# A three-stage transformer block on one core: latents and first rotations merged into one stretch, the second feed-forward stage begun inside the last attention unit, norm-chain temporaries moved to PSUM

### What does this kernel compute?

```python
x = x + 0.5 * ffn(layernorm(x))          # f1
x = x + attn(layernorm(x))               # attn normalizes again inside
x = x + 0.5 * ffn(layernorm(x))          # f2, the same weights as f1

def ffn(x):                              # 8 experts of width 128, all of them computed
    w = routing_weights(x, Wr, temp)     # sigmoid, zone mask, two best as fallback, normalized
    gate, up = einsum('btd,edi->beti', x, Wg), einsum('btd,edi->beti', x, Wu)
    e_out = einsum('beti,eid->betd', silu(gate) * up, Wd)
    return einsum('bte,betd->btd', w, e_out)

def attn(x):                             # 16 heads of 64, sequence of 1024, 4 sequences
    h = layernorm(x) * ln_scale + ln_bias
    c_q, c_kv = h @ w_down_q.T, h @ w_down_kv.T      # latents of 64
    q, k, v = heads(c_q @ w_up_q.T), heads(c_kv @ w_up_k.T), heads(c_kv @ w_up_v.T)
    q, k = rope(q), rope(k)
    return softmax(q @ k.T / 8) @ v @ w_out.T + x
```

### What does the change do?

Latents and prologue become one stretch: each engine's order of work in it is a string of letters (`pe_start`, `dve_start`, `act_start`, `pool_start`), so that rotations and maxima stand between the chunks of latents. In it the 32 residual updates go from DVE to ACT, and the low halves of four rotated chunks from DVE to POOL; `yn` and `h32` take other buffers, and transposes have one PSUM bank instead of two. The start of f2 (`late`) is spread over the last three units of attention: statistics in units 61 and 62, the norm chain, the transposes, the router and the routing in unit 63; the f2 buffers now lie behind those that attention still reads. The norm chains keep their temporaries in PSUM (`in_psum`; the one in the prologue in SBUF), take several groups of eight columns in one chain where they can, and start with reductions instead of sums. The routing chain keeps its temporaries in PSUM too.

```diff
-        stat6 = sb("stat6", [P, 2, TB, 6])
-        mean, var, m_sum, m_dif, v_sum = (sb(n, [P, 2, TB]) for n in ("mean", "var", "mean_sum", "mean_dif", "var_sum"))
+        stat6 = sb("stat6", [P, GT, 6])
+        m_dif = sb("mean_dif", [P, GT])
...
+        in_sbuf = sb("chain_temporaries", [P, 8, GT])
+        in_psum = ps[:, 4, 0:8 * GT].rearrange("p (c n) -> p c n", c=8)
...
+            for n in range(3):
+                link(lambda: nc.vector.tensor_tensor(tmp, minus_half, root, ALU.mult))
+                link(lambda: nc.vector.tensor_tensor(tmp, tmp, root, ALU.mult))
+                link(lambda n=n: nc.vector.scalar_tensor_tensor(result if n == 2 else root, tmp, 1.5, root, ALU.add, ALU.mult))
...
+            ms, vs, md_, m_, var_, v_e, m_h, tm = (home[:, c, at_g] for c in range(8))
+            m_e = stat6[:, at_g, 1]
...
+            do(lambda: nc.vector.tensor_reduce(ms, stat6[:, at_g, 1:5:3], AX.X, ALU.add))
+            do(lambda: nc.vector.tensor_reduce(vs, stat6[:, at_g, 2:6:3], AX.X, ALU.add), 2)
+            do(lambda: nc.vector.scalar_tensor_tensor(md, m_e, 2.0, ms, ALU.mult, ALU.subtract), 2)
+            do(lambda: nc.vector.scalar_tensor_tensor(md_, m_e, 2.0, ms, ALU.mult, ALU.subtract), 3)
+            do(lambda: nc.vector.tensor_scalar(m_, ms, 0.5, None, ALU.mult), 4)
+            do(lambda: nc.vector.scalar_tensor_tensor(md, md_, 0.25, md, ALU.mult, ALU.mult), 2)
+            do(lambda: nc.vector.scalar_tensor_tensor(var_, vs, 1.0 / D, md, ALU.mult, ALU.add))
+            do(lambda: nc.vector.tensor_scalar(v_e, var_, EPS, None, ALU.add))
+            inverse_root(do, v_e, m_h, rt, tm, rt)
...
+            def temporaries(p):
+
+                bank, small = (6, ps[:, 7, 256:256 + 3 * TB]) if p == 0 and not first else (5, ps[:, 4, 8 * GT:8 * GT + 3 * TB])
+                parts = ps[:, bank, :].rearrange("p (c n) -> p c n", n=TB * E)
+                return (parts[:, 0:2, :], parts[:, 2:4, :], *(parts[:, c, :].rearrange("p (t e) -> p t e", e=E) for c in range(4, 8)),
+                        *(small[:, TB * c:TB * c + TB] for c in range(3)))
...
+                start = [lambda: transpose(0, 0), lambda: transpose(0, 1), lambda: router(0), lambda: weight_rows(0, 0),
+                         lambda: weight_rows(0, 1), lambda: gate_up(0, 0, 0), lambda: gate_up(1, 0, 1), lambda: pe.wait_ge(s_wt, 2)]
+                return start, [lambda: pe.sem_inc(s_dn, 2), lambda: turns(turn)]
...
+                return start + [tanhs, lambda: rows(0, 0), lambda: rows(0, 1)], [lambda: silu(0, 0, 0), lambda: turns(turn)]
...
+                        jobs = [(route(t + 1), {k: 8 for k in range(7, 11)})]
+                        if t == 0:
+                            jobs.append((norm(v, *((3, 2) if first else (4, 1)), s_ch, norm_at[0], s_rstd, in_psum)[0],
+                                         {0: 4, 2: 4, 3: 4, 4: 4, 5: 4, 11: 5, 12: 5, 13: 5, 14: 5}))
...
+                    if first and t >= 2:
+
+
+                        parts, an_at[0] = norm(v, *((1, 2) if t == 2 else (3, 1)), s_an, an_at[0], s_ann, in_psum, True)
...
+                if not first:
+                    parts, norm_at[0] = norm(v, 1, 3, s_ch, 0, s_rstd, ps[:, 6, 0:8 * GT].rearrange("p (c n) -> p c n", c=8))
+                    return parts + [lambda: lo(0, 0), lambda: lo(0, 1), lambda: logits(0)] + route(0), [rest]
...
-                for q in range(NQ + 1):
-                    some_norm(6)
-                    if q < NQ:
-                        v.wait_ge(s_yn, q + 1)
-                        for n in range(4 * q, 4 * q + 4):
-                            nc.vector.tensor_scalar(xs[:, n, :], xs[:, n, :], rstd_1[:, TB + n:TB + n + 1], nmr[:, TB + n:TB + n + 1],
-                                                    ALU.mult, ALU.add).then_inc(s_yr, 1)
-                            some_norm(1)
...
+        yn = p32_even[:, 0, :].rearrange("p (s j d) -> p s j d", s=2, j=4)
+        h32 = p32_even[:, 1, :].rearrange("p (s n) -> p s n", s=2)
...
-        before = [letters[c].pop(0) for c in "rrrrrrrrrraaaaaarraaaaaarraaaambbbbbbbbbb"]
+        pe_start = "tlrtrlrtrrrrrlrtrrrlttlaaaaaalaataaaaatrblbaarblabmbbbSbbb"
+        dve_start = "NNlrrlrrNrrrrrrrlNlraaaalaaaaaaaaalrbbaalrbabmlbbbbbb"
+        act_start = "nnfhxnfhncfcxcnnfchhfxnfxchxhncffhxxxh"
+        pool_start = "ssossoososssoooossososoos"
+        before = [letters[c].pop(0) for c in pe_start if c in letters]
...
+        sync, tensor, scalar, gpsimd, vector = ffn("f2", ra_at)
+        LATE_PE, LATE_ACT = {7: 2, 8: 1, 14: 1}, {6: 2, 7: 1, 8: 1, 9: 1, 14: 1}
+        EARLY_DVE = {s: 1 for s in range(4, 16)}
+        LATE_DVE = {1: 4, 2: 14, 3: 2, 6: 1, 8: 1, 9: 4, 10: 6, 11: 4, 12: 2, 13: 4, 14: 7}
...
+                        if c < 7:
+                            pe.wait_ge(s_llo, 3 * half_ + kind_ + 1)
...
+                def transposes(q):
+                    pe.wait_ge(s_yn, q + 1)
+                    if q >= 1:
+                        pe.wait_ge(s_h32, q)
+                    for j in range(4):
+                        last = nc.tensor.transpose(ps[:, 0, P * j:P * j + P], yn[:, q % 2, j, :], ident[:])
+                    last.then_inc(s_yT, 1)
+
+                def latents(q):
+                    pe.wait_ge(s_h32, q + 1)
+                    if q >= 2:
+                        pe.wait_ge(s_llo, 3 * (q - 1))
+                    for k in range(2):
+                        nc.tensor.matmul(ps[:, 2 + 2 * k + q % 2, :], wdn[:, k].rearrange("p r n -> p (r n)"), h32[:, q % 2, :],
+                                         start=True, stop=True).then_inc(s_lat, 1)
+                    if q >= 1:
+                        pe.wait_ge(s_llo, 3 * q)
+                    for j in range(4):
+                        last = nc.tensor.matmul(ps[:, 1, DH * j:DH * j + DH], h32[:, q % 2, P * j:P * j + P], wdn[:, 1, 0, :],
+                                                start=(j == 0), stop=True, skip_group_check=True)
+                    last.then_inc(s_lat, 1)
...
+                        if left == 0 and s in LATE_PE:
+                            pe.wait_ge(s_mr, n)
+                            for _ in range(LATE_PE[s]):
+                                late.pop(0)()
...
+                for part in late:
+                    part()
                 for m, item in enumerate(after):
                     misc(item, UNITS, 0, n + m, (n + m) % 2, [n + 1, n + 2])
+                for part in second:
+                    part()
...
-                        if n % 2 == 1 and 3 <= n < 11:
-
-                            c = (n - 3) // 2
-                            v.wait_ge(s_rh, c + 1)
-                            b_, h_ = buffer_of(c)
-                            nc.vector.tensor_tensor(r_lo[:, b_, :, h_], rc[:, c % 2], r_hi[:, b_, :, h_], ALU.subtract).then_inc(s_rl, 2)
+                    norm_parts = norm(v, B, 1, s_an, an_at[0], s_ann, in_sbuf, True)[0]
+                    todo, ql = list(before), 0
+                    for c in dve_start:
+                        if c == "N":
+                            for part in norm_parts[:11]:
+                                part()
+                            del norm_parts[:11]
+                        elif c == "l":
+                            latents_low(ql)
+                            ql += 1
+                        else:
+                            n = len(before) - len(todo)
+                            misc(todo.pop(0), 0, 0, n, n % 2)
+                    assert not todo and ql == NQ and not norm_parts
 
...
+                        if left < 3:
+                            if left == 0 and s == 2:
+                                v.wait_ge(s_mr, n)
+                            for _ in range(min((LATE_DVE, EARLY_DVE, EARLY_DVE)[left].get(s, 0), len(late))):
+                                late.pop(0)()
...
+                def residual(q):
+                    act.wait_ge(s_yn, q + 1)
+                    for n in range(4 * q, 4 * q + 4):
+                        nc.scalar.activation(xs[:, n, :], xs[:, n, :], ACT.Identity, scale=rstd_1[:, TB + n:TB + n + 1],
+                                             bias=nmr[:, TB + n:TB + n + 1]).then_inc(s_yr, 1)
...
-                    for c in range(6):
-                        rot_hi(c)
+                    done = dict.fromkeys("nxfhc", 0)
+                    for c in act_start:
+                        {"n": normed, "x": residual, "f": affine, "h": latents_high, "c": rot_hi}[c](done[c])
+                        done[c] += 1
+                    assert [done[c] for c in "nxfhc"] == [NQ, NQ, NQ, NQ, 6]
...
-                    for c in range(6):
-                        for i in range(2):
-                            rot_sum(c, i)
-                        if c >= 4:
-                            for i in range(2):
-                                rot_lo(c, i)
-                    rot_sum(6, 0)
+                    done = dict.fromkeys("so", 0)
+                    for c in pool_start:
```

(241 more changed lines are left out.)

609 lines of the change are left out of this document (199 added, 410 removed).

### What does the profiler show before the change?

How to read it: one execution, slowest core, us unless ns; L and a number is a source line. 1 busy time by engine, 2 the same in 40 slices (tenths; PEclk the granted TensorE clock), 3 DMA queues, 4 the chain that set the end, 5 groups by cost and what they waited for, 6 DMA issues and landing times. The chain is left out here.

```text
span 1672.9 us, 47969 instructions
## 1 busy us (share of the span) xinstructions
PE 1560.3 (93%) x19008; PEld 1024.6 (61%) x19008; DVE 1464.2 (88%) x3079; ACT 1215.7 (73%) x1679; POOL 1297.8 (78%) x904
## 2 busy tenths in 40 slices
PE   3899884999999999999999999999999999957999
PEld 2566640566666666666666666666666666635666
DVE  4788887899999999999999999999999998746663
ACT  3333261788888888888888888988888888843442
POOL 1454505799999999999999999999999997723555
PEclk9999985999999999999999999999999999968999
DMA  5333302021111112211111112112111211002333
GB/s 169 95 102 99 104 1 76 12 68 40 40 44 45 49 31 57 51 40 40 49 49 31 50 43 56 40 40 59 30 49 35 64 40 40 2 1 96 116 121 126
DMA packets 65629, 96.17 MB, mean 57 GB/s; under 512 B 11776, under 2 KB 24064, under 8 KB 65152
## 3 DMA queue, kind: packets, MB, share of 16 engines
q1 hardware_dynamic: 62320, 92.18, 20.1%
q10 hardware_dynamic: 3088, 0.92, 0.2%
HBM read 40.24 MB, written 2.36 MB: 25 GB/s over the span
## 5 line engine op out<-in xcount | busy, mean ns | idle before, releaser
L1208 POOL TENSOR_TENSOR area<-area 128x1024 f16<-128x1024 f32 (+1 forms) x512 | 833.8, 1647 | 82.9 <-ACT area L1171 75.8
L1076 DVE TENSOR_REDUCE area<-ps 128x1 f32<-128x512 f32 x1024 | 665.4, 685 | 16.6 <-PE ps L963 12.9
L1169 ACT ACTIVATE area<-ps 128x1024 f16<-128x1024 f32 x512 | 525.6, 1027 | 145.5 <-PE ps L990 145.4
L1007 PE MATMUL ps<-cv_all,area 128*128 128x65 f16 x4096 | 454.9, 193 | 3.3 <-POOL area L1208 3.2
L1009 PE MATMUL ps<-cv_all,area 128*128 128x64 f16 x4096 | 456.8, 195 | 0.0
L1011 PE MATMUL ps<-cv_all,area 128*128 128x65 f16 x4096 | 453.7, 192 | 0.0
L1009 PEld LDWEIGHTS ps<-cv_all,area 128*128 128x128 f16 x4096 | 381.3, 97 | 78.9
L1007 PEld LDWEIGHTS ps<-cv_all,area 128*128 128x128 f16 x4096 | 383.9, 97 | 63.2 <-issue 9.7
L963 PE MATMUL ps<-area 128*128 128x512 f16 x1024 | 393.1, 384 | 13.9 <-DMA area<-area 9.0
L989 PE MATMUL ps<-area 128*128 128x512 f16 x1024 | 388.7, 380 | 1.7 <-DVE area L1105 0.4
L990 PE MATMUL ps<-area 128*128 128x512 f16 x1024 | 389.0, 380 | 0.0
(11 more groups left out here) (156 smaller groups left out, 2271.3 us busy)
## 6 DMA issues: line engine op xcount, KB each, us to landing
area<-area SPq DMA_DIRECT2D x384, 128.0 KB, 2.7
area<-f_w_rows_in_dram SPq DMA_DIRECT2D x128, 256.0 KB, 3.2
xg<-in_x SPq DMA_DIRECT2D x4, 512.0 KB, 7.6
out_x<-xg SPq DMA_DIRECT2D x3, 512.0 KB, 4.4
area<-in_wup SPq DMA_DIRECT2D x1, 1024.0 KB, 7.9
cs<-in_rope SPq DMA_DIRECT2D x1, 1024.0 KB, 8.6
area<-area SPq DMA_DIRECT2D x64, 2.0 KB
area<-in_wo ACTq DMA_DIRECT2D x1, 512.0 KB, 6.7
```

The lines of the kernel that those rows point to most:

```text
L1007: nc.tensor.matmul(o, p_hi[:, s % 4, c:c + P], latents[:, 0:DH + 1], start=first, stop=False, skip_group_check=True)
L1076: nc.vector.tensor_reduce(mx[:, hd, kh, qt:qt + 1], bank, AX.X, ALU.max).then_inc(s_mr, 1)
L1169: nc.scalar.activation(p_hi[:, s % 4, :], sc, ACT.Exp, scale=0.125).then_inc(s_e16, 1)
L1208: nc.gpsimd.tensor_tensor(p_lo[:, s % 4, c0:], src[:, (s // 2) % 2, :], p_hi[:, s % 4, c0:], ALU.subtract).then_inc(s_pp, 1)
```

### What were the times without the change?

| | |
|---|---|
| median of 3 executions | 1675.15 us (1670.72 to 1676.22) |
| the profiled execution | 1674.69 us, span 1672.9 us |
| granted TensorE clock, mean | 0.969 of full speed |
| busy, PE | 1560.3 us (93%) |
| busy, DVE | 1464.2 us (88%) |
| busy, POOL | 1297.8 us (78%) |
| busy, ACT | 1215.7 us (73%) |

### What was expected?

The prediction took attention's units as bound by TensorE and left them alone, acting where TensorE starves: 22 + 25 - 3 + 5 = 49 us less, giving 1626 us, range 1606 to 1646.

### What happened to the run time?

The kernel now needs 3.4% less time.

The changed kernel takes 1617.88 us (1616.81 to 1619.58, 4 executions) against 1675.42 us before (4 executions): ratio 0.9661, 95% interval 0.9645 to 0.9676, or 57.5 us less. The profiled execution has a span of 1616.0 us against 1672.9.

A forecast was written before the change was run, and what follows sets the result against it.

The forecast's parts named there:

- Feed-forward f1: In f1, fewer and shorter chains let DVE answer sooner; of some 15 us idle in four turns, 5 us gained.
- Latents and first rotations: Latents and prologue, 200 to 300 us: two chains interleaved to the busiest engine's length, 78 us for 100, 22 less.
- The start of f2, sized at 25 us less 3: POOL's 38.4 us wait after attention: norms, transposes, router, routing move into unit 63; 25 us off, 3 given back.
- The way in which it could have been slower: Merged stretch: orders block each other, clock stays 0.5 (30 us more), unit 63 grows by f2's saving; 1700 us, chance 0.04.

### Why was the prediction right in the whole and wrong in its parts?

The prediction was 1626 us from a sum of 49 us, and the kernel takes 1617.9, 57.5 us less than before. The main cause of the measured outcome is the move of the temporaries of the norm and routing chains from SBUF to PSUM, which the prediction did not weigh by itself. Put back into SBUF they cost the changed kernel 26.2 us (1644.1), and moved to PSUM alone in the kernel before they gain 25.5 us (1650.3). The start of f2 within the last unit comes second (taken away, 20.8 us more: 1638.7), the residual updates on ACT third (back on DVE, 10.1 us more: 1628.0). The three taken away one at a time add up to 57.1 of the 57.5 us, though they are not independent: 6.8 of the 26.2 us arise within the units of attention, most of them in the last one, where the start of f2 runs beside POOL.

- **Feed-forward f1, sized at 5 us, gained 19.7.** The step said that fewer and shorter chains let DVE answer sooner, and took 5 of some 15 us of idle PE. What failed is the size, and the weight put on fewer: with PSUM temporaries and as many operations as before f1 falls from 172.0 to 152.7 us; with fewer operations in SBUF only to 166.0; with both it is 152.3. So fewer operations add 0.4 us to what PSUM brings. A small DVE operation that needs SBUF for two inputs, or is a 32-bit `tensor_scalar` from SBUF to SBUF, often lasted until POOL's 1.27 us multiply ended: 45 of 252 took over 0.4 us in f1 before, 43.4 us together, and every one ended with an operation of POOL. After, 1 of 139 took over 0.4 us. The means of the kernel before showed it (1206 ns and 169 ns for the same kind of operation on eight columns) and were not read. The idle time was also taken from one window, 3.7 of 40 us; over all of f1 PE was idle 172.0 - 151.4 = 20.6 us. Now PE is busy 147.8 of 152.3 us, and little is left there.
- **Latents and first rotations, sized at 22 us, gained 10.** The step took 100 us, from 200 to 300, as the stretch to be shortened, and 78 as its new length: about 62 us of DVE work and 15 us of waits. The 100 was wrong: f1 ended at 214.6 us and the first exponential came at 296.4, so 81.8 us were there to be shortened. A window that is cut by the clock holds its neighbours' work, here 13.4 of the 78.4 us of DVE that the step counted, 12.0 of them in the tail of f1 (columns as in the windows of f1 above):

```profile
200.00:214.60 14.60, 8.75 (x55) 6.15 (x55) 11.97 (x24) 1.19 (x2) 3.80 (x3) 1.00 0.00 0
```

  That the new stretch took 72.8 us to the first exponential, and 78.6 to the first context product, close to the 78, is luck. DVE was busy 65.0 us in the stretch itself; less the updates (9.8) and the low halves (6.1) the step's own way gives 49 us of DVE, and with its 15 us of waits 64. DVE was busy 58.9 us instead. Some 6.7 of the 9.8 us between are the norm chain that stayed in SBUF: 7 of its small operations took 0.87 to 1.20 us for about 0.17, each ending with a rotation sum or a low half of POOL, which the merge had put beside it. So the merge itself made DVE's work dearer. With the updates back on DVE, where they are dearer too (14.0 us for 9.8), the merged stretch with its four low halves on POOL took 83.0 us for 81.8 before, no gain without the move of the updates. Whether that move would bring as much without the merge was not tried. What counts is the load of the busiest engine, as the prediction said: the stretch was DVE's busy time plus 13 to 17 us in all three kernels.
- **The start of f2, sized at 25 us less 3, gained 31.6 less 9.8.** The net, 22 and 21.8, came out by luck: both terms were too small, by 6.6 and 6.8 us. The gap from the last context product to f2's first multiply fell from 37.1 to 5.5 us; the one long wait of POOL left there is 8.5 us for the weight rows from DRAM, which began before the last context product. The price is unit 31: 31.1 us from first to last exponential before, 37.8 after, and 0.8 to 0.9 us in each of the two units before it, for 24 statistics on a DVE that is nearly full there (18.4 of 20 us from 1380 us on). In the last unit PE does more and waits more; its stretch after (1412.4 to 1456.4 us) and before (1441.5 to 1477.4), and then two of PE's waits after:

```profile
1412.40:1456.40 44.00, 36.20 (x569) 25.75 (x568) 28.05 (x85) 36.51 (x55) 27.28 (x18) 0.94 0.01 2
```
```profile
1441.50:1477.40 35.90, 32.20 (x534) 22.81 (x532) 17.94 (x35) 30.85 (x40) 27.27 (x18) 0.99 0.01 2
```
```profile
PE ps L430 <- DVE xt_lo L597: 2.9, 1, 2.9
...
PE ps L452 <- DVE area L658: 2.5, 1, 2.5
```

  PE is busy 4.0 us longer, at a granted clock of 0.94 for 0.99, and idle 4.1 us longer: it stands at f2's transposes and weight rows for DVE's low halves and routing chain (2.9 and 2.5 us), while attention's products wait behind them in the same program.
- **f2 itself was left out and gained 4.4 us.** It is the same cause as in f1: f2 takes 158.3 us in the changed kernel with SBUF temporaries, and 154.2 in the kernel before with PSUM temporaries alone.
- **The way in which it could have been slower did not come.** The merged orders do not block each other for long, and the mean granted clock of the stretch rose from 0.70 to 0.83.

Summed, 14.7 us too few for f1, 12 too many for the merged stretch, 4.4 too few for f2 and 1 us before f1's first multiply: the whole came out within 8.1 us because errors cancelled.

### What carries over to other kernels?

When small operations of one engine have very different means for the same shape, look at what runs beside the long ones; if they end together with another engine's operation, move the operands, not the operations: here PSUM temporaries gave 25 to 26 us, and 45% fewer small operations in f1 (139 for 252) on top of that 0.4. Size a merged stretch from milestones (last addition, first exponential), not from round windows, as its busiest engine's work plus the waits seen before, and ask what the merge puts beside that engine's operations: here they became 6.7 us longer. Work moved into a running stage costs at in-order engines: 9.8 of 31.6 us were given back there.

### What did the runs show of the hardware?

POOL's multiply, reading and writing SBUF (1.27 us before and after), made some DVE operations wait to its end, and not others beside it. In the kernel before, waiting were those with two tensor inputs in SBUF (L654, L660, L233, L234) and 32-bit `tensor_scalar` from SBUF to SBUF (L281, L229). Not waiting were reductions (0.21 us for 64 columns from SBUF) and element-by-element operations with at most one SBUF input, 0.15 to 0.23 us long also beside a running POOL multiply. The Trainium skill says so in "SBUF — State Buffer", section "Who interferes with whom": VectorE and GpSimd share one pair of SBUF ports; a VectorE instruction in a two-port mode, or with two SBUF inputs beside a GpSimd instruction that reads SBUF, contends for it, and the second to come is blocked until the first is done. This trace agrees, with 45 of 45 long operations ending 0.02 to 0.08 us after one of POOL's.

The place still open to it is the merged stretch of the changed kernel, where the one chain left in SBUF runs beside POOL's rotations; three of its lines there (busy us, mean ns), against 0.16 us for the like operations of this chain in the kernel before, none of which was long:

```profile
L236 DVE SCALAR_TENSOR_TENSOR rstd<-chain_temporaries,rstd 128x8 f32<-128x8 f32 x5 | 3.9, 774 | 0.2
...
L234 DVE TENSOR_TENSOR chain_temporaries<-chain_temporaries,rstd 128x8 f32<-128x8 f32 x6 | 3.0, 506 | 0.2
L235 DVE TENSOR_TENSOR chain_temporaries<-chain_temporaries,rstd 128x8 f32<-128x8 f32 x6 | 2.6, 436 | 0.1
```

Seven of its operations are long, 7.9 us together, and each ends 0.02 us after a rotation sum or a low half of POOL. What that chain would gain in PSUM was not tried.
